# Expert loop: the table made behind gate and up, and the low part of w_up on GpSimd

### What is the reference?

```python
logits = x2 @ gate_w.T
top_w, top_i = jax.lax.top_k(softmax(logits), 8)
...
xg = zeros((E * C + 1, d)).at[safe_loc].set(x2[tok])[:E * C].reshape(E, C, d)   # E = 64, C = 256
h = silu(einsum('ecd,edf->ecf', xg, w_gate)) * einsum('ecd,edf->ecf', xg, w_up)
y = einsum('ecf,efd->ecd', h, w_down).reshape(E * C, d)
out = zeros((T, d)).at[tok].add(y[loc] * flat_w[:, None])
```

### What does the change do?

TensorE makes the table of e+2 after gate and up of e instead of before them. VectorE's `tell` for e+2 moves from the start of a pass to a place behind the low part of x of e+1. The low part of w_up is subtracted by GpSimd, at the end of its pass, instead of by VectorE.

```diff
--- before.py
+++ after.py
@@ -1381,7 +1381,7 @@
     with ExitStack() as stack:
         sb, banks, sem = scoped(nc, stack)
         GROUP, RING = 8, 4
-        LOW_ON_POOL = ""
+        LOW_ON_POOL = "u"
 
         raw = {w: sb("raw_" + w, [P, RING, KT * FE]) for w in "gud"}
         cut = {w: sb("cut_" + w, [P, 2, 2, KT * FE], F32R) for w in "gud"}
@@ -1568,9 +1568,9 @@
 
             def body(i):
                 for q in range(GROUP):
+                    gate_up(i, q)
                     if not ends(i, q, 2):
                         tabulate(i, q, 2)
-                    gate_up(i, q)
                     if not ends(i, q, 1):
                         turn(i, q, 1)
                     if not begins(i, q, 1):
@@ -1680,8 +1680,6 @@
             def body(i):
                 for q in range(GROUP):
                     e = i * GROUP + q
-                    if not ends(i, q, 2):
-                        tell(i, q, 2)
                     if not ends(i, q, 1) and "g" not in LOW_ON_POOL:
                         low_part("g", i, q, 1)
                     dve.wait_ge(s["tanh_done"], e + 1)
@@ -1696,6 +1694,8 @@
                         .then_inc(s["h_made"], 1)
                     if not ends(i, q, 1):
                         low_part_x(i, q, 1)
+                    if not ends(i, q, 2):
+                        tell(i, q, 2)
                     dve.wait_ge(s["h_hi"], e + 1)
                     dve.tensor_tensor(hcut[:, q % 2, 1, :], hT[:, :], hcut[:, q % 2, 0, :], ALU.subtract)\
                         .then_inc(s["h_lo"], 1)
```

### What did one profiled run look like?

The page is one execution under the profiler, slowest core; times in us unless marked ns, Lnnn a source line. Parts: engine busy times, 40 slices in busy tenths (PEclk is TensorE's granted clock), DMA queues, the critical chain, the costliest instruction groups (busy, mean ns, idle before and its releaser), DMA issues. The chain is left out here.

```text
span 3185.4 us, 39857 instructions
## 1 busy us (share of the span) xinstructions
PE 2669.6 (84%) x12312; PEld 1975.7 (62%) x12312; DVE 2390.0 (75%) x3613; ACT 1090.7 (34%) x1963; POOL 1707.2 (54%) x1049
## 2 busy tenths in 40 slices
PE   4888888888888888888889699999388888888887
PEld 2455555555555555555555488778378888888886
DVE  3499999999999999999999736665565555666554
ACT  2323232223222232233223233333144444444444
POOL 0267556755665666556656444333145555555554
PEclk8999998888889888988899899999588888888888
DMA  8310000000000000001000201001356666666665
GB/s 246 141 33 20 24 23 33 23 20 23 33 23 20 23 33 23 20 23 33 28 15 23 118 29 41 12 28 40 136 173 188 197 197 190 192 188 188 197 198 93
DMA packets 100835, 262.00 MB, mean 82 GB/s; under 512 B 11104, under 2 KB 19680, under 8 KB 100320
## 3 DMA queue, kind: packets, MB, share of 16 engines
q1 hardware_dynamic: 61024, 173.31, 16.3%
q0 software_dynamic: 28672, 67.13, 9.2%
q10 hardware_dynamic: 11008, 20.19, 1.8%
HBM read 193.21 MB, written 67.37 MB: 82 GB/s over the span
## 5 line engine op out<-in xcount | busy, mean ns | idle before, releaser
L478 POOL TENSOR_TENSOR wsum<-wsum,pick 128x1056 f32<-128x1056 f32 x240 | 638.1, 2659 | 70.5 <-DVE pick L808 53.6
L808 DVE TENSOR_SCALAR pick<-idx,g_lut 128x1056 f32<-128x1056 int32 x256 | 449.9, 1758 | 0.0
L1478 POOL DMA_INDIRECT out<-y_e,rows x128 | 249.5, 1949 | 353.4 <-ACT y_e L1607 323.7
L536 ACT ACTIVATE attn<-ps_s,nmax 128x512 f32<-128x512 f32 x256 | 174.8, 685 | 741.8 <-DVE nmax L758 741.8
L462 POOL TENSOR_TENSOR qrot<-prod 128x512 f32<-128x512 f32 x128 | 162.4, 1291 | 355.9 <-DVE prod L742 355.9
L115 PE MATMUL ps_s<-kvT,qp 128*128 128x512 f32 x256 | 133.7, 522 | 248.7 <-ACT attn L536 207.5
L115 PEld LDWEIGHTS ps_s<-kvT,qp 128*128 128x128 f32 x256 | 56.4, 220 | 355.2 <-ACT attn L536 258.0
L612 PE MATMUL ps_q<-xT,wq 128*128 128x512 f32 x512 | 233.0, 598 | 8.5 <-DMA wq<-in_wq 8.5
L674 PE MATMUL ps_t<-attnT,kv 128*128 128x512 f32 x512 | 230.3, 592 | 0.8 <-ACT attnT L545 0.8
L788 DVE MAX8 top<-left 128x8 f32<-128x512 f32 x304 | 209.1, 688 | 14.8
L1688 DVE SCALAR_TENSOR_TENSOR u_e<-th_e,ps_tgu 128x512 f32<-128x512 f32 x64 | 44.1, 688 | 207.7 <-ACT th_e L1622 207.7
(11 more groups left out here) (224 smaller groups left out, 7560.3 us busy)
## 6 DMA issues: line engine op xcount, KB each, us to landing
raw_g<-in_w_gate SPq DMA_DIRECT2D x64, 512.0 KB, 4.5
raw_u<-in_w_up SPq DMA_DIRECT2D x64, 512.0 KB, 6.3
raw_d<-in_w_down SPq DMA_DIRECT2D x64, 512.0 KB, 3.7
idx<-in_idx SPq DMA_DIRECT2D x16, 528.0 KB, 3.6
via_lutw<-wsum ACTq DMA_DIRECT2D x16, 528.0 KB, 2.8
lw<-via_lutw SPq DMA_DIRECT2D x11, 768.0 KB, 11.9
fold<-in_woT ACTq DMA_DIRECT2D x4, 1024.0 KB, 21.3
x_sb<-in_x SPq DMA_DIRECT2D x4, 1024.0 KB, 18.4
```

The costliest lines, as they stand in the source:

```text
L478: pool.tensor_tensor(wsum[:, :], wsum[:, :], pick[:, k % PICKS, :], ALU.add)\
L536: act.activation(attn[:, b % 2, j, :], ps_s[j % 2][:, :], ACT.Exp, bias=nmax[:, b % 2, j:j + 1], accum_out=esum[:, b % 2, j:j + 1]).then_i ...
L808: dve.tensor_scalar(pick[:, k % PICKS, :], idx[:, :], float(k), g["lut"][:, k:k + 1], ALU.is_equal, ALU.mult).then_inc(s["picked"], 1)
L1478: pool.indirect_dma_start(a["acc"][:, :], bass.IndirectOffsetOnAxis(ap=rows[:, qq, n:n + 1], axis=0), y[:, qq % 2, n, :], None, compute_op ...
```

### What were the times without the change?

| | us |
|---|---|
| median of three runs (lowest, highest) | 3161.28 (3146.71, 3162.54) |
| profiled execution | 3187.13 |
| its span | 3185.4 |
| one pass of the expert loop (start of a table to the next, 2604.93 to 2618.58) | 13.65 |
| granted TensorE clock, whole span; 2600 to 2800 | 0.889; 0.87 |
| busy in 2600 to 2800: PE, DVE, ACT, POOL | 174.2, 120.0, 94.8, 106.6 |

### What happened to the run time?

Slower: a run takes 7.6% more time than it did.

The kernel took 3402.4 us (median of four runs, 3367.65 to 3404.16) against 3153.99 us for the kernel before (3145.12 to 3162.54): a ratio of 1.0762, interval 1.0683 to 1.0841. It is slower, by more than the range given.

A forecast was written before the change was run, and what follows sets the result against it. A ring through GpSimd's in-order work was to bound each pass: 13.65 to 14.25 us, with 1.3 us of low clock on up 15.0 to 15.5 us, adding 85 to 120 us over 64 passes: 3255 us, range 3180 to 3305.

The forecast's parts named there:

- a ring of waits: Expert loop: up of one expert through GpSimd's in-order work to up of the next; 15.0 to 15.5 us per pass.
- the ring's sum: Up 2.84 us, table, transposes through low part of x 2.56, telling, GpSimd's start, gather and values, subtraction: 13.65 to 14.25 us.
- the gather with the values: On GpSimd, gathering the told rows of expert e+2 and then making the values: 4.00 us in the sum.
- the low clock on up: TensorE, waiting some 3 us before up, would run up at a low granted clock: 1.3 us more per pass.
- table 1.0: TensorE's table of e+2, made after up of e: about 1.0 us in the sum.
- telling 0.5: Telling the rows of e+2, after the low part of x: 0.5 us, an estimate.
- GpSimd's start 0.3 to 0.9: GpSimd's start, between the telling and the gather: 0.3 to 0.9 us, an estimate.
- subtraction 2.45: GpSimd's low part of w_up of e+1, after the values and before up of e+1: 2.45 us.
- Relieving VectorE of one subtraction: VectorE loses the subtraction of w_up in each pass; no size was given.

### Why the prediction missed

The forecast was 3255 us, in a range of 3180 to 3305 us; the kernel took 3402.4 us, where the kernel before took 3153.99 us. The direction and the mechanism, a ring of waits that bounds the pass, were right. The step that failed is the size of two terms in the ring's sum: the gather with the values, and the low clock on up.

- **The main cause was named and is shown: a ring through GpSimd's order.** With the table behind up and the subtraction of w_up behind the gather on an engine that runs in order, up of one expert waits for table, telling, gather, values and subtraction, all of which wait for up of the expert before. The pass grew from 13.53 to 16.94 us, and in most passes TensorE idled 4.41 us ahead of up, until w_up was subtracted. Only both halves together do that: with the table and its reading out moved alone it was 12.75 us (the kernel took 3120.79 us), with the subtraction moved alone 13.54 us (3176.62 us), and with both halves but the subtraction placed ahead of the gather 12.79 us (3115.68 us for the kernel, ratio to before 0.9855, interval 0.9772 to 0.9939).
- **The slower engine alone was not the cause.** The subtraction takes 2.35 us on GpSimd where VectorE took 1.23. The Trainium skill (GPSIMD Engine Reference, section Key points) calls VectorE about twice as fast for elementwise work, and these two rows agree. But with the subtraction ahead of the gather it took 2.91 us, and the kernel was faster than before.
- **First missed term: the gather and the values, 4.00 us in the sum, took 4.78 us.** The gathers' 1.0 us was read where no VectorE instruction with two inputs in SBUF was running as they started. After the change the first gather starts 0.36 us into the subtraction of w_down and the second 0.14 us into that of w_gate, with the pick between them; together the gathers take 3.98 us instead of 2.31 us. The values, now clear of VectorE's subtraction of w_up, fell from 1.67 to 0.80 us. With those three VectorE instructions held back until GpSimd had subtracted, each gather took 1.0 us again, and the pass 14.26 us (kernel 3212.73 us); of the 2.68 us that the pass lost, 1.68 us are the gathers', the rest is a faster up.
- **Second missed term: the low clock on up, 1.3 us in the sum, was 2.1 us (4.94 against 2.84).** The price was taken from gate behind a wait of 1.70 us and a table; after the change up stood behind a wait of 4.41 us (the forecast had some 3 us) with no table between. Which of the two made it larger was not tried. With that wait filled by 4.4 us of matmuls of no use the granted clock stayed at 1.00, up took 2.93 us on the mean, and the kernel took 3286.33 us, 116 us less.
- Together the two missed terms add 1.6 us to a ring put at 15.0 to 15.5 us, 16.6 to 17.1 us, where 17.06 us was measured. The other terms stood: table 1.0 against 1.02, telling 0.5 against 0.37, GpSimd's start 0.3 to 0.9 against 0.88, subtraction 2.45 against 2.34.
- The 1.6 us are about 102 of the 147 us by which the forecast fell short. Some 26 us more fit its base: the rows were read in an execution of 3187.13 us, and the longer passes were added to a median of 3161.28 us. Where the quicker executions save those 26 us no trace shows. The rest is a ring near the upper end of its sum and a forecast a little below the middle of its own.
- **Relieving VectorE of one subtraction gained nothing by itself.** The forecast named it without a number. With the subtraction moved alone VectorE idled 1.52 us for up to end where it had idled 0.38, and the pass stayed at 13.54 us.
- What bounds the loop at a mean of 12.75 to 12.79 us once the ring is open, with the table moved alone or the subtraction ahead of the gather, where 10.5 to 12 us was expected, is read from the traces and was not tried: the transposes wait for gathered rows (87.3 and 91.5 us over the loop), the gather waits for told rows (231.2 and 118.7 us), and telling waits for the transposes of the expert before.

### What carries over to other kernels?

Before work moves to an engine that runs in order, write down what stands ahead of it there and what that waits for; if the chain leads back to the consumer of the moved work, its full length becomes the least time of a pass, however idle the engine is (GpSimd was 53% busy here before). Two moves that are harmless or good alone can close such a ring together, and the place in the queue then matters more than the length of the instruction. Price each link in the surroundings that it will have: what the other engines do at that moment, and what TensorE did just before.

### What did the runs show of the hardware?

- An indirect gather on GpSimd took 1.0 us, and 1.73 and 1.93 us in a pass in which VectorE ran subtractions and a compare with both inputs in SBUF; holding those back restored 1.0 us. What counted was the instruction already running as the gather started: in the loops of the changed kernel and of three of its variants all 402 such gathers ended 0.82 to 0.90 us after that instruction. Where such an instruction started only during a gather (90 cases, in the kernel before and two variants), the gather took 0.98 to 1.00 us. The multiplication that makes the values took 1.18 us behind such a subtraction and 0.34 us without. The Trainium skill (GPSIMD Engine Reference, section Key points) says that GpSimd shares its SBUF interfaces with VectorE, with contention from instructions with two SBUF inputs; the traces agree (1.0 us against 1.73 and 1.93 us).
- TensorE gained from useless work: 4.4 us of matmuls per pass in place of idling made the kernel 116 us shorter, as the granted clock stayed at 1.00 and the matmuls of up behind them took 0.28 to 0.29 us each instead of 0.39 to 0.41 us.
- The clock is not a fixed price per pass: with VectorE held back, behind waits of 2.72 and 2.73 us, up took 5.26 us in one pass and 4.44 us in the next, and 2.91 us in others of the same execution behind waits of 2.73 and 2.74 us.
